# A ViT block on eight cores: LayerNorm's normalisation moved to ScalarE, the last image's attention by thirds, no quarter sums, and a new order of steps

### What is the reference?

```
h = h + attn1(layernorm(h))     # causal, 12 heads of 16, biases
h = h + ffn(layernorm(h))       # router of 8 experts (top 2), low-rank delta on qkv,
                                # then attention without a mask, 12 heads of 16, projection
```

### Which lines change?

Five things change. `normal` moves from DVE to ACT, as `scale * h1 + bias` with scale `rstd` and bias `centre_by`, the negative mean times `rstd`; for this DVE's `token_var` gets a second small instruction and GpSimd's `deviation2` a second product. The `quarters` steps are dropped. For the last image alone the steps from `av2` to `heads2` exist three times, one for each group of four heads (`av2t0` to `heads2t2`); its `out2` adds the groups in the order 2, 0, 1. `av1` waits for `pads` too. And `PLAN`, `SLOTS` and `FILLS` have new numbers throughout: 116 fills instead of 130.

```
-    "normal": (6154, 8631, 11608, 14685, 16549, 18370, 24432, 25426),      (dve)
+    "normal": (5871, 8102, 11398, 13620, 16650, 17676, 23606, 24710),      (act)
-    "quarters0": (None, None, None, None, None, 8443, 10042, 10370),
+    "quarters0": (None, None, None, None, None, None, None, None),
@@ deviation2 (GpSimd)
-  pool.tensor_tensor(rstd[:], rstd[:], minus_half[:, :].unsqueeze(1).broadcast_to([128, 2, 1]), ALU.pow).then_inc(pool_done, 1)
+  make(pool.tensor_tensor(rstd[:], rstd[:], minus_half[:, :].unsqueeze(1).broadcast_to([128, 2, 1]), ALU.pow))
+  pool.wait_ge(const_made, made[0])
+  pool.tensor_tensor(centre_by[:], centre_by[:], rstd[:], ALU.mult).then_inc(pool_done, 1)
@@ hidden (ACT)
-  act.wait_ge(dve_done, at(i, before=("stats", "normal", "result"), depth=H1_DEPTH))
+  act.wait_ge(dve_done, at(i, before=("stats", "result"), depth=H1_DEPTH))
+  act.wait_ge(act_done, at(i, before=("normal",), depth=H1_DEPTH))
@@ normal, now on ACT
+  act.wait_ge(act_done, at(i, "hidden"))
+  act.wait_ge(pool_done, at(i, "deviation2"))
+  act.wait_ge(pe_done, at(i, before=("xt",), depth=2))
+  for tt in range(2):
+      ins = act.activation(xh[i % 2][:, tt, :], h1[i % H1_DEPTH][:, tt, :], ACT.Identity,
+                           scale=rstd[:, tt, :], bias=centre_by[:, tt, :])
@@ token_var (DVE)
-  dve.wait_ge(dve_done, at(i, before=("normal",)))
+  dve.wait_ge(act_done, at(i, before=("normal",)))
   dve.wait_ge(dve_done, at(i, "moments"))
+  dve.tensor_scalar(centre_by[:], bag[:, :, 0:1], -1.0, None, ALU.mult)
   dve.tensor_scalar(rstd[:], bag[:, :, 1:2], EPS, None, ALU.add).then_inc(dve_done, 1)
@@ normal, on DVE
-  dve.wait_ge(pool_done, at(i, "deviation2"))
-  dve.wait_ge(pe_done, at(i, before=("xt",), depth=2))
-  for tt in range(2):
-      ins = dve.tensor_scalar(xh[i % 2][:, tt, :], h1[i % H1_DEPTH][:, tt, :], bag[:, tt, 0:1], rstd[:, tt, :], ALU.subtract, ALU.mult)
@@ av1 (PE)
+  pe.wait_ge(act_done, at(0, "pads"))
@@ out2 (PE), last image
+  claim(i, "out2", after=("heads2t2",))
+  for t in (2, 0, 1):
+      pe.wait_ge(dve_done, at(i, f"heads2t{t}"))
+      for tt in range(2):
+          ins = pe.matmul(place("out2", i)[:, SL * tt:SL * tt + D], o_t2[i % 2][:, t, 128 * tt:128 * tt + 128],
+                          wp2[:, t, :], start=(t == 2 and tt == 0), stop=(t == 1), skip_group_check=True)
```

More of the change, by code:

```diff
@@ L90 @@
[L90 to L97, removed]
@@ new lines @@
+    "out_rows": (3097,),
+    "turned_q": (3463,),
+    "turned_k": (3291,),
+    "turned_v": (3377,),
+    "turned_b": (4057,),
+    "turned_p": (3147,),
+    "turned_r": (3851,),
+    "spaced_b": (3549,),
+    "spaced_p": (2022,),
+    "pooled": (1772, 3570, 4994, 6307, 8454, 9050, 10330, 12101),
+    "tokens": (1946, 3776, 5168, 6531, 9163, 9397, 11413, 16907),
+    "spread": (2194, 4043, 5713, 6978, 9598, 10301, 15148, 20138),
[9 rows of a table added]
+    "route": (6408, 8554, 12213, 14664, 17884, 19023, 24061, 25019),
@@ L205 @@
+    "hwt": (7148, 9341, 13190, 15177, 18317, 20155, 24923, 25532),
[14 rows of a table added]
+    "cen_turn": (898,),
+    "gram": (1131,),
+    "fold": (1719,),
+    "mix_fold": (2125,),
+    "out_fold": (2986,),
+    "turn_q": (3276,),
+    "turn_k": (3243,),
+    "turn_v": (2834,),
+    "turn_b": (3933,),
+    "turn_p": (3083,),
+    "turn_r": (3309,),
 }
 SLOTS = {
-    "pooled": (4, 2, 6, 3, 1, 3, 4, 7),
-    "tokens": (3, 7, 6, 1, 6, 4, 2, 7),
-    "spread": (0, 0, 2, 1, 5, 5, 1, 3),
[9 rows of a table removed]
-    "route": (2, 7, 5, 5, 0, 0, 1, 0),
@@ L245 @@
+    "fold": (1,),
+    "mix_fold": (1,),
+    "out_fold": (1,),
+    "turn_q": (7,),
+    "turn_k": (1,),
+    "turn_v": (0,),
+    "turn_b": (4,),
+    "turn_p": (6,),
+    "turn_r": (6,),
 }
 FILLS = {
-    ('cen_turn', 0): 9,
-    ('gram', 0): 2,
-    ('pooled', 0): 13,
-    ('tokens', 0): 5,
-    ('fold', 0): 7,
-    ('turn_k', 0): 6,
-    ('spread', 0): 6,
-    ('mix1', 0): 5,
-    ('mx1_1', 0): 7,
-    ('turn_q', 0): 2,
-    ('pooled', 1): 2,
-    ('tokens', 1): 1,
-    ('spread', 1): 1,
@@ L262 @@
-    ('mx1_0', 1): 2,
-    ('tokens', 2): 4,
-    ('spread', 2): 2,
-    ('route', 0): 5,
-    ('hwt', 0): 1,
-    ('tokens', 4): 3,
-    ('mt1', 3): 1,
-    ('hwt', 1): 1,
-    ('mx2_2', 1): 2,
-    ('pooled', 7): 1,
-    ('out1', 3): 1,
-    ('tokens', 7): 2,
+    ('cen_turn', 0): 12,
+    ('fold', 0): 13,
+    ('pooled', 0): 1,
+    ('mix_fold', 0): 6,
+    ('mix1', 0): 6,
+    ('mx1_1', 0): 2,
+    ('out_fold', 0): 5,
+    ('turn_k', 0): 2,
+    ('pooled', 1): 1,
+    ('turn_b', 0): 5,
+    ('mx1_0', 1): 1,
@@ L274 @@
+    ('av1', 0): 1,
+    ('out1', 0): 1,
+    ('out1', 1): 3,
+    ('spread', 3): 2,
+    ('hwt', 0): 1,
+    ('st1_1', 2): 2,
+    ('out1', 2): 1,
+    ('av1', 4): 1,
+    ('av1', 5): 1,
     ('mx2_0', 2): 1,
-    ('out2', 1): 2,
+    ('out2', 1): 1,
     ('st2_0', 2): 2,
-    ('av2', 2): 2,
-    ('mt1', 6): 1,
-    ('hwt', 5): 3,
-    ('st2_2', 3): 1,
-    ('mix1', 7): 1,
-    ('mx1_0', 7): 1,
-    ('out2', 3): 1,
-    ('out1', 6): 1,
-    ('av1', 7): 1,
-    ('xt', 6): 4,
-    ('xt', 7): 1,
-    ('st2_0', 6): 3,
@@ L289 @@
-    ('mx2_2', 7): 2,
-    ('st2_2', 6): 1,
+    ('route', 4): 1,
+    ('xt', 5): 1,
+    ('av2', 2): 1,
+    ('mx2_1', 3): 1,
+    ('mt2', 3): 3,
+    ('mx1_1', 7): 2,
+    ('st1_1', 7): 2,
+    ('out1', 6): 2,
+    ('st2_0', 4): 1,
+    ('xt', 6): 2,
+    ('st2_2', 4): 2,
+    ('st2_0', 6): 5,
+    ('st2_2', 6): 3,
     ('mt2', 7): 2,
-    ('av2', 7): 5,
-    ('out2', 6): 4,
+    ('av2', 6): 4,
+    ('av2t1', 7): 4,
+    ('out2', 7): 9,
 }
@@ L1058, in _ @@
                                             probs[0:T1, 1, 4 * t + j, :], start=False, stop=True)
+                    ins.then_inc(pe_done, 1)
+                elif step[:4] == "av2t":
+                    t = int(step[4])
+                    claim(i, step, after=("values2", *(("probs2_2a", "probs2_2b") if t == 2 else ("probs2_0a", "probs2_0b", "probs2_1a", "probs2_1b"))))
+                    for j in range(4):
+                        pe.matmul(place(step, i)[32 * j:32 * j + 32, 0:T], va[i % 2][:, 0, 4 * t + j, :],
+                                  probs[:, 0, 4 * t + j, :], start=True, stop=False)
+                    for j in range(4):
+                        ins = pe.matmul(place(step, i)[32 * j:32 * j + 32, 0:T], va[i % 2][0:T1, 1, 4 * t + j, :],
+                                        probs[0:T1, 1, 4 * t + j, :], start=False, stop=True)
+                    ins.then_inc(pe_done, 1)
+                elif step == "out2" and i == N_IMAGES - 1:
+                    claim(i, "out2", after=("heads2t2",))
+                    pe.wait_ge(act_done, at(0, "turned_p", "pads"))
+                    wait_weights(pe, "weights_e")
+                    for t in (2, 0, 1):
[3 more added lines that the diff above has]
+                                            wp2[:, t, :], start=(t == 2 and tt == 0), stop=(t == 1), skip_group_check=True)
                     ins.then_inc(pe_done, 1)
@@ L1430, in _ @@
                 elif step == "moments":
-                    dve.wait_ge(dve_done, at(i, before=("token_var", "normal")))
+                    dve.wait_ge(dve_done, at(i, before=("token_var",)))
                     dve.wait_ge(dve_done, at(i, "stats"))
```

181 lines of the change are left out of this document (96 added, 85 removed), and 224 rows, old and new, of tables (PLAN, SLOTS, STEPS).

### Where does the old version spend its time?

How to read it: one execution, slowest core, us unless ns; L and a number is a source line. 1 busy time by engine, 2 the same in 40 slices (tenths; PEclk the granted TensorE clock), 3 DMA queues, 4 the chain that set the end, 5 groups by cost and what they waited for, 6 DMA issues and landing times. The chain is left out here.

```text
span 326.9 us, 8635 instructions; the slowest of 8 cores (320.8 to 326.9 us)
## 1 busy us (share of the span) xinstructions
PE 289.1 (88%) x3498; PEld 217.9 (67%) x3498; DVE 212.6 (65%) x501; ACT 155.6 (48%) x357; POOL 77.5 (24%) x104
## 2 busy tenths in 40 slices
PE   4789797969699999999989999999998989997873
PEld 1265665747588877787868776877776668884543
DVE  8716764865858775886754875980597863497443
ACT  4043551442462529453486646338524737723570
POOL 5124366074599784200000010000000000000000
PEclk9599997977999999999999999999999979999999
DMA  7999999168079200000000000000000000000001
GB/s 177 220 234 228 225 235 222 44 186 209 1 214 304 77 0 5 3 0 23 0 2 3 2 19 3 2 21 2 0 22 2 2 2 0 3 22 19 2 2 37
DMA packets 7171, 22.65 MB, mean 69 GB/s; under 512 B 965, under 2 KB 4251, under 8 KB 7132
## 3 DMA queue, kind: packets, MB, share of 16 engines
q1 hardware_dynamic: 7132, 22.11, 27.4%
HBM read 20.89 MB, written 1.21 MB: 68 GB/s over the span
## 5 line engine op out<-in xcount | busy, mean ns | idle before, releaser
L1511 DVE TENSOR_REDUCE mxp<-psum 128x4 f32<-128x788 f32 x48 | 44.7, 971 | 9.7 <-PE psum L793 9.5
L775 PE MATMUL psum<-ident_b 128*128 128x512 bf16 x130 | 39.6, 416 | 5.8 <-POOLq L678 2.4
L1381 DVE TENSOR_REDUCE mxn<-psum 118x2 f32<-118x236 f32 (+1 forms) x64 | 37.1, 640 | 11.4 <-PE psum L819 11.4
L1268 ACT ACTIVATE probs<-psum 128x788 f32<-128x788 f32 x48 | 36.5, 832 | 14.4 <-PE psum L801 14.2
L736 POOL TENSOR_TENSOR xs<-xs 112x896 f32<-112x896 f32 x18 | 37.5, 2100 | 0.0
L762 POOL TENSOR_TENSOR rstd<-rstd,minus_half 128x2 f32<-128x2 f32 x8 | 5.5, 691 | 126.0 <-DVE rstd L1441 124.4
L1368 DVE TENSOR_REDUCE part<-xs 112x14 f32<-112x896 f32 (+2 forms) x24 | 26.8, 1136 | 7.2 <-POOL xs L742 3.9
L775 PEld LDWEIGHTS psum<-ident_b 128*128 128x128 bf16 x130 | 11.7, 104 | 22.8 <-issue 6.4
L801 PE MATMUL psum<-qs,ks 32*128 32x197 f32 x384 | 22.6, 349 | 2.9 <-ACT probs L1268 2.8
L793 PE MATMUL psum<-ks,qk 16*128 16x197 f32 x384 | 22.1, 347 | 3.0 <-ACT probs L1268 1.2
L1076 ACT ACTIVATE o_t<-psum 128x394 f32<-128x394 f32 (+1 forms) x16 | 9.3, 583 | 31.9 <-PE psum L982 18.6
(11 more groups left out here) (221 smaller groups left out, 611.8 us busy)
## 6 DMA issues: line engine op xcount, KB each, us to landing
xs<-in_x_dram SPq DMA_DIRECT2D x24, 784.0 KB, 11.8
out_dram<-y SPq DMA_DIRECT2D x8, 96.0 KB
probs<-in_L_ffn_Wqkv_dram SPq DMA_DIRECT2D x1, 432.0 KB
out_dram<-y SPq DMA_DIRECT2D x8, 51.8 KB
probs<-in_L_attn_w_attn_dram SPq DMA_DIRECT2D x1, 288.0 KB
p<-in_L_ffn_Bm_dram SPq DMA_DIRECT2D x1, 288.0 KB
p<-in_L_ffn_Wproj_dram SPq DMA_DIRECT2D x1, 144.0 KB, 7.1
probs<-in_L_attn_w_attn_dram SPq DMA_DIRECT2D x1, 144.0 KB
```

Of the source, the lines that this page charges most:

```text
L775: pe.matmul(bank_of(step, i, 0), ident_b[:], ident_b[:].unsqueeze(1).broadcast_to([128, 4, 128]), start=True, stop=True, skip_group_check= ...
L1268: act.activation(dst, pair_of(f"st2_{n}", i, g, 0, 2, SL)[:, :, :, 0:T], ACT.Exp, scale=SC2).then_inc(act_done, 1)
L1381: ins = dve.tensor_reduce(mxn[0:rows, t, quads[0]:quads[-1] + 1, g:g + 2, NQ].rearrange("p m g -> p g m"), pair_of(f"mx1_{step[5]}", i, g, ...
L1511: dve.tensor_reduce(dst, pair_of(f"mx2_{n}", i, g, 0, 2, SL)[:, :, :, 0:T], AX.X, ALU.max, negate=True).then_inc(dve_done, 1)
```

### What were the times without the change?

| | us |
|---|---|
| runs of the kernel before (three) | 326.54, 327.91, 329.19 |
| median | 327.91 |
| the profiled execution | 328.66 |
| its span on the slowest core, number 3 | 326.9 |
| spans of the eight cores | 320.8 to 326.9 |

### Faster or slower?

The edit saved 2.5% of the run time.

| | before | after |
|---|---|---|
| median of the runs, us | 327.25 (four, 326.54 to 329.19) | 319.56 (four, 318.08 to 321.58) |
| ratio of after to before, 95% interval | | 0.9752 [0.9718, 0.9785] |
| profiled execution, us | 328.66 | 318.86 |
| spans of the eight cores, us | 320.8 to 326.9 | 308.8 to 317.1 |

The changed kernel is 2.5% faster. Its slowest core is number 3 again, and all rows are of that core unless they say otherwise. First the page: busy times, granted clock, and the chain by engine [against rows 1, 2].

A forecast was written before the change was run, and what follows sets the result against it. TensorE, 88% busy, was taken as the bound, so only its waits and unread fills could pay. Terms -4.0 - 1.8 + 0.6 + 0 - 1.3 - 1.0 = -7.5 us from 328.66, less 0.75 as a median: 320.4 us, range 313.5 to 327.

The forecast's parts named there:

- The start: First image: `fold` ahead of `pooled` and fewer fills let its chain start 3.96 us earlier; -4.0 us, ends 0 and -5.3.
- The rival that the start's gain is handed back later: After the start: an earlier first image waits for the second, as images come only as fast as loaded; 325.4 us, chance 0.14.
- The first normalisation: First image: moving `normal` to ScalarE removes TensorE's 2.35 us wait ahead of `xt`; -1.8 us, ends 0 and -2.35.
- The rival that the stall moves to VectorE's small instruction: VectorE's instruction for `centre_by` is held up to 2.1 us by a half sum, plus 4.2 for quarter sums; 326.7 us, chance 0.07.
- The other images' chain: Other seven images: statistics to `xt` grows 1.24 us each, mostly hidden by other images' work; +0.6 us, ends 0 and +14.3.
- the slower rival: Images between 60 and 250 us: `normal` waits for GpSimd on ScalarE, holding exponentials TensorE needs; 334.1 us, chance 0.07.
- Quarter sums: Dropping nine GpSimd sums lengthens VectorE's sums by 4.2 us, but TensorE is busy from 90 to 110; 0, ends -1 and +4.2.
- The tail: Last image: thirds save 2.7 us, image 6's logarithm and exponential moved ahead cost 1.4; -1.3 us, ends -3.2 and +1.4.
- The rest of the order: Remaining reordering removes TensorE idle time, the largest piece 2.70 us at 80 to 90 us; -1.0 us, ends -2.7 and +3.
- The clock: The slower stretch of clock at 70 to 80 us stays as it is; 0, ends -3.4 and +3.4 us.
- The rival that it stays up: The clock drop in the 70s goes with the 2.35 us wait before it; 315.7 us, chance 0.20.

The follow-up runs named there:

- the three variants tried: Against the changed kernel: `consts_ident` first on GpSimd, 321.68 us; `pooled` and `tokens` ahead of `fold`, 318.64; both edits plus six fills at `gram`, 320.50.

### Why the prediction came near, and where its steps failed

Forecast 320.4, measured 319.56. The total was met; the steps were not all, and several errors cancelled, so that it came this near is in part luck. In the profiled execution it went from 328.66 to 318.86, -9.8, where the sum was -7.5.

- **The start, -4.0: failed.** +1.2 on the slowest core. The step took `squares` out from behind `fold` and did not ask what `fold` is then put ahead of: `pooled`, 4.16 us after its input. It also took fills as 0.24 us each, and they ran at half clock, 0.44. The rival that the start's gain is handed back later did not come true: there was no gain to hand back on most cores, and where there was, it reached the end (core 4). Lowered stretches in this part cost core 3 3.4 us before (6.8 us of half clock) and 6.8 after; with half their length taken out it gained 2.2, and cores 4 and 0, by the same reckoning, 0.4 and 0.6. The fourteen fills between `pooled` and the first scores were as predicted; the 4 us at `mix1` came on core 4 alone (-3.8), which kept its clock. With `pooled` first `mix1` came 1.3 to 3.5 us earlier than on the changed kernel's core 3, part of it by shorter lowered stretches.
- **The first normalisation, -1.8 (0 to -2.35): right in size**, 2.35 to 0.46 or less, -1.9. Wrong in whose it is: the run with VectorE's pair shows that the order removes it alone. The rival that the stall moves to VectorE's small instruction came true once an image in eight, for 0.79 us of its 2.1.
- **The other images' chain, +0.6: wrong in sign.** The GpSimd product took 0.20 us, not 0.69, and "other images' work hides it" holds for images 1 to 4 only: two thirds of 9.0 us added there reach the end. That is the mechanism of the slower rival, shown at 185 us; it did not decide here because the change makes the chain only 0.2 + 0.17 + 0.27 us longer, well under the 1.4 us an image from which the prediction saw a loss. The move to ScalarE as a whole, in this order, is worth 3 to 4 us (forecast 1.2), and the first `xt` has next to nothing of it, so the other images gain, where the sum had a loss. The sum had no term for the waits and the lowered stretch near 178 us that VectorE's pair brings; what in VectorE's queue makes them is not shown.
- **Quarter sums, 0 (-1 to +4.2): the wrong question.** In the old order +1.6, inside the bounds and by the cause that was priced, VectorE's longer sums; in the new one, -12, far outside. The step did not ask when GpSimd is done with the last tiles.
- **The tail, -1.3: right in mechanism, off in size.** Thirds -2.2 (forecast -2.7; 8.77 us against 8.3), image 6's two steps +2.1 (forecast +1.4): -0.1.
- **The rest of the order, -1.0: about right on two cores.** It was not tested by itself and is what is left between `mix1` and `qk2` of image 0: core 3 gains 9.6, of which 1.9 are the stall and 5.1 two lowered stretches (3.4 + 6.8 us at half clock), which leaves 2.6; core 4 10.0 - 2.1 - 6.8 = 1.1; core 0 5.0 - 2.4 - 1.7 = 0.9.
- **The clock, 0: wrong twice.** The rival that it stays up came true from 50 to 95 us and was larger than priced (5.1 on core 3, not 3.4), and at the start the clock took 3.4 more. The reason given for 0, that the first stretches owe nothing to the stall, was right, and it was read too calmly: they got worse.

Taking core 3's terms against the forecast: start +5.2, stall -0.1, tail +1.2, order -1.6, clock from 30 to 95 us -5.1, the stretch to the last `mt2` -1.3 against +0.6: -1.9. Sum -2.3, and -7.5 - 2.3 = -9.8. It closes because the order's term is a remainder; what it shows is which errors cancelled: +6.4 of start and tail against -8.7 of the others.

What stays open: why the clock falls at about 12 us on nearly every core. On core 3 it follows a wait of 0.96 us ahead of `cen_turn` and falls into one of 1.97 ahead of `gram`, but none of the three variants tried took it away; leaving those waits out was not tried. The new `SLOTS` and the further wait of `av1` were not tested by themselves either.

### What carries over to other kernels?

Price an edit with the order that it comes in: the same nine sums cost 12 us or saved 1.6, and one stall was covered by the order alone and halved by the move alone. When a step is moved ahead, ask which input of the step that it passes is ready, and at what clock both run. Where short waits stand in a row on TensorE, six idle matmuls kept the full clock late in the run, on all eight cores of the profiled execution, for 0.6 us of delay; eleven did so for 1.1.

### What did the runs show of the hardware?

- Lowered stretches came in lengths of 3.4, 6.8 and 10.2 us at half clock (1.2 of 2.4 GHz; the 13 fills took 5.73 against 2.98 us). Those traced back here begin in or behind waits of TensorE, one of 1.3 to 2.7 us (70, 94, 118, 179 and 189 us) or a row of 0.3 to 1.0 (253 and 289 us); but the same code fell at 253 us on one core and at 289 on another, in one execution.
- A core that escaped them ran 6 to 8 us ahead of its neighbours (308.8 against 315.0 to 317.1), and the slowest core sets the time.
- GpSimd's product of 128 x 2 took 195 ns, its power of the same tile 690. ScalarE's copy with a scale and a bias by partition took 534 ns for 192 columns, at most 578, beside half sums too.
